# Counting the first 15 bits of a threshold search on a 16-bit copy of the penalties

**Trace summary.** The page is one execution under the profiler, slowest core; times in us unless marked ns, Lnnn a source line. Parts: engine busy times, 40 slices in busy tenths (PEclk is TensorE's granted clock), DMA queues, the critical chain, the costliest instruction groups (busy, mean ns, idle before and its releaser), DMA issues. The chain is left out here.

```text
span 858.1 us, 15898 instructions; the slowest of 8 cores (849.0 to 858.1 us)
## 1 busy us (share of the span) xinstructions
PE 686.8 (80%) x5744; PEld 447.6 (52%) x5744; DVE 518.0 (60%) x1753; ACT 424.5 (49%) x1001; POOL 88.7 (10%) x80
## 2 busy tenths in 40 slices
PE   4958777866479999999999998677699678857885
PEld 2422222213346666666666665256688447734773
DVE  3638999997985655546565562359853346335542
ACT  1029999995236655656656563142100244433542
POOL 1300000004730000000000000000000133103220
PEclk9977777867579999999999999859655578877885
DMA  3100000000000000000000000020000100020000
GB/s 89 46 25 13 13 26 13 25 0 10 1 1 10 2 10 2 10 3 10 11 1 11 1 2 2 0 81 2 4 3 2 30 0 1 1 94 16 1 1 6
DMA packets 11485, 12.40 MB, mean 14 GB/s; under 512 B 3976, under 2 KB 8848, under 8 KB 11408
## 3 DMA queue, kind: packets, MB, share of 16 engines
q1 hardware_dynamic: 11408, 11.39, 4.7%
HBM read 11.25 MB, written 0.13 MB: 13 GB/s over the span
## 5 line engine op out<-in xcount | busy, mean ns | idle before, releaser
L850 ACT ACTIVATE prob<-prob,nmax 128x256 f32<-128x256 f32 (+7 forms) x128 | 98.8, 772 | 93.6 <-DVE nmax L762 93.6
L284 ACT ACTIVATE yT<-pen,cand 128x1024 bf16<-128x1024 f32 (+1 forms) x124 | 114.2, 923 | 0.6
L762 DVE CUSTOM_DVE_ANT_0 prob<-ps,pen 128x256 f32<-128x256 f32 (+7 forms) x128 | 91.2, 753 | 33.4 <-PE ps L666 32.6
L686 PE MATMUL ps<-ident,prob 128*128 128x128 f32 x576 | 84.1, 285 | 16.0 <-ACT pT L862 16.0
L666 PE MATMUL ps<-kT,qT 64*128 64x512 f32 (+3 forms) x384 | 82.6, 544 | 8.8 <-DVE nmax L762 8.5
L702 PE MATMUL ps<-pT,v 128*64 128x128 f32 x1152 | 79.3, 283 | 12.6 <-DVE pT L774 11.4
L702 PEld LDWEIGHTS ps<-pT,v 128*64 128x64 f32 x1152 | 63.6, 140 | 46.8 <-ACT pT L862 25.3
L686 PEld LDWEIGHTS ps<-ident,prob 128*128 128x128 f32 x576 | 62.9, 143 | 37.1 <-ACT pT L862 21.7
L774 DVE COPY pT<-ps 128x128 f32<-128x128 f32 (+3 forms) x96 | 46.9, 489 | 52.1 <-PE ps L686 51.5
L310 DVE TENSOR_SCALAR_CACHE_REDUCE yT<-pen,cand 128x640 bf16<-128x640 f32 (+2 forms) x93 | 62.5, 697 | 0.4
L862 ACT ACTIVATE pT<-ps 128x512 f32<-128x512 f32 (+2 forms) x96 | 51.6, 537 | 6.2 <-PE ps L686 5.5
(11 more groups left out here) (352 smaller groups left out, 1318.8 us busy)
## 6 DMA issues: line engine op xcount, KB each, us to landing
pack<-in_packs SPq DMA_DIRECT2D x9, 256.0 KB, 2.5
wst<-in_qkv_packs SPq DMA_DIRECT2D x8, 192.0 KB, 2.3
wqkv<-in_wqkv SPq DMA_DIRECT2D x2, 768.0 KB, 5.4
srelu<-in_rope SPq DMA_DIRECT2D x2, 512.0 KB, 3.7
w<-in_w SPq DMA_DIRECT2D x2, 341.0 KB, 3.1
xp<-in_x SPq DMA_DIRECT2D x1, 512.0 KB, 4.2
wprojT<-in_wprojT SPq DMA_DIRECT2D x1, 512.0 KB
wo<-in_wo SPq DMA_DIRECT2D x2, 256.0 KB, 6.8
```

The source lines that it names most:

```text
L284: nc.scalar.activation(m.junk[:, joff(t):joff(t) + P * (t + 1)], m.pen[:, t, 0:P * (t + 1)], ACT.Sign, bias=m.candf[:, i:i + 1], scale=-1. ...
L686: ins = nc.tensor.transpose(m.ps[:, GB[g % 3], (k - k0) * P:(k - k0 + 1) * P], m.prob[:, u % 4, k * P:(k + 1) * P], m.ident[:])
L762: nc.vector.tensor_tensor_reduce(m.prob[:, u % 4, 0:w], m.psf[:, score_bank(t, h) * HALF:score_bank(t, h) * HALF + w], m.pen[:, t, 0:w], 1 ...
L850: nc.scalar.activation(m.prob[:, u % 4, 0:w], m.prob[:, u % 4, 0:w], ACT.Exp, bias=m.nmax[:, u % 4:u % 4 + 1], scale=-1.0, accum_out=m.esu ...
```

**Starting point.**

- time, median of 3 runs: 861.99 us (858.54 to 864.87)
- the profiled execution: 859.91 us, its span 858.1 us
- ScalarE counts of the search (L284): 124 instructions, 114.2 us
- VectorE counts of the search (L310): 93 instructions, 62.5 us
- start of an accumulator read of ScalarE to the start of its next count: 0.09 us as a rule (81.00 to 81.09 us)
- from 62.00 to 190.60 us: ScalarE busy 126.16 us, VectorE busy 117.85 us

**Task.**

```python
# per batch row, T = 1024 keys, budget = int(T * 0.2)
penalty = cumulative_sum_over_earlier_queries(relu(att[head 0]))
att = att - penalty
# row i keeps the min(budget - 1, i + 1) smallest penalties (and its own key)
att = where(keep, att, -inf)
y = softmax(att) @ v
# beside it, on the same input: 16 experts and a shared one
y_ffn = (silu(x @ w_gate) * (x @ w_up)) @ w_down, mixed by the top 8 scores
```

**Change tried.** The upper 16 bits of a float32 are a bfloat16. VectorE copies the upper halves of tiles 4, 3 and 1 to `m.high`, a part of the memory of `yT` behind that of the counts' output. For the first 15 bits (30 to 16), where the lower 16 bits of a candidate are zero, it counts on that copy; for the other 16 bits it counts on `pen` as before. ScalarE's counts are as they were.

```diff
-    FIRST_STEPS = 2
+    HIGH_BITS = 15
...
     def dve_start(self, dve):
         nc, m = self.nc, self.m
         n = self.add(nc.vector.memset(m.few[:], float(2 ** (self.BITS - 1))))
+        for t in self.DVE_1 + self.DVE_2:
+            halves = m.pen[:, t, 0:P * (t + 1)].bitcast(BF16).rearrange("p (w two) -> p w two", two=2)
+            n = self.add(nc.vector.tensor_copy(self.high(t), halves[:, :, 1]))
         dve.wait_ge(self.step, n)
...
+    def high(self, t):
+        return self.m.high[:, joff(t):joff(t) + P * (t + 1)]
...
-            n = self.add(nc.vector.tensor_scalar(m.junk[:, joff(t):joff(t) + P * (t + 1)], m.pen[:, t, 0:P * (t + 1)],
+            src = self.high(t) if bit < self.HIGH_BITS else m.pen[:, t, 0:P * (t + 1)]
+            n = self.add(nc.vector.tensor_scalar(m.junk[:, joff(t):joff(t) + P * (t + 1)], src,
                                                  m.candf[:, i:i + 1], 0.0, ALU.is_lt, ALU.add,
                                                  accum_out=m.count[:, i:i + 1]))
...
     m.junk = flat["yT"].bitcast(BF16)
+    m.high = m.junk[:, joff(NT):2 * joff(NT)]
```

**Forecast.** The prediction took ScalarE to bound the threshold search, its 2.44 us of idle time capping the gain. Late candidate -1.2 us and copies +0.2 us sum to -1.0 us: 862.0 becomes 861.0 us, range 857 to 866.

**Effect.** New time over old: 0.9947, so faster.

Over 20 runs of each kernel the median is 858.18 us with the change and 865.5 us without it; the ratio is 0.9947, with a 95% interval of 0.9922 to 0.9971. So the kernel got about 0.5% faster, a little over 4 us, where 1 us (0.1%) was forecast. The profiled execution took 858.18 us and has a span of 856.4 us.

A forecast was written before the change was run, and what follows sets the result against it.

The forecast's parts named there:

- ScalarE sets the pace of the search: Threshold search, some 129 us: ScalarE, not VectorE, is the limit, busy 126.16 of 128.60 us; its instructions stay unchanged.
- its idle time of 2.44 us is the ceiling: Threshold search: less work on VectorE can gain at most ScalarE's total idle time, 2.44 us.
- whether VectorE's counts would take half the time from the 16-bit copy, or the same: VectorE's three counts, first 15 bits: halved, VectorE sheds about 16 of 31 us; if the form does not speed up, nothing.
- a late candidate: Group (6, 5, 2), bits without silu: ScalarE's next count starts after 0.30 us, usually 0.09; 6 x 0.2 = 1.2 us gained.
- the three copies at 2.1 us: Ahead of the first candidates: 1408 elements copied, priced like counts of the same widths; barely hidden, perhaps 0.2 us shows.
- Its sum: Whole kernel: -1.2 us (late candidate) + 0.2 us (copies) = -1.0 us, no change that can be seen.

**Why the forecast of almost no change was right for the search and missed the gain.**

**The main cause.** The gain does not come from the search. It comes from three more VectorE instructions standing ahead of all later stages: they move the later instructions to another place in VectorE's program, and with that the moments at which VectorE stands still for about 0.35 us. Three memsets of one column each in place of the copies, with no copy and no 16-bit count, bring the mean span of the eight cores from 853.3 to 850.2 us, as the change does (850.0 us beside 853.4 us before, and 851.8 us in the runs of the result); the same memsets in the last stage leave it at 853.1 us. The copies alone, with all bits counted in float32, give 850.5 us.

**The forecast held that ScalarE sets the pace of the search, and that its idle time of 2.44 us is the ceiling of what less work on VectorE can give.** Right, and shown from both sides. With VectorE's counts shortened by 9.0 us the search got 0.9 us shorter; with ScalarE's largest count shortened by 6.4 us it got 2.8 us shorter, the rest being taken up by waits for VectorE, which is nearly as busy. The changed kernel's search took 125.7 us on the mean of the cores against 125.9 before.

**It left open whether VectorE's counts would take half the time from the 16-bit copy, or the same.** It was the second: 877, 739 and 474 ns from the 16-bit copy and 877, 740 and 474 ns from float32. The Trainium skill, "SBUF — State Buffer", section "Who interferes with whom", counts the tensor-scalar form that also writes out its accumulator among those that do not enter the two-port modes. The trace agrees: the 640-element count takes 877 ns from either source.

**It took back 1.2 us from a late candidate: 0.2 us in each of six bits in which ScalarE has no silu eviction to do and stands idle for VectorE's new candidate.** This term failed. It presupposed faster counts, the case that the forecast itself had left open, and was yet put into the sum in full; with equal counts the late start remained, 0.31 us after and 0.30 us before. Its size was fair: with VectorE relieved of 9.0 us the search did give 0.9 us. The search's share of the gain was 0 and not 1.2 us.

**It priced the three copies at 2.1 us, barely hidden, with 0.2 us showing.** Mis-sized. The three copies took 1.0 us, half of what the counts that they were priced by take for the same widths, and nothing of it shows. ScalarE's first count started 0.49 us behind the start of its last combT copy, and 0.50 us before the change.

**Its sum turned 862.0 into 861.0 us.** Both terms of that sum came out as nothing, and the step that failed beside them is one not written down, that stages whose instructions do not change keep their times. They did not: the attention went from 323.0 to 322.2 us and the last stretch from 26.5 to 25.5 us, of which 0.4 us is one meeting of the engines (1.60 to 1.17 us). The measured ratio was 0.9947 where 0.9988 was forecast; run again it was 0.9960 (0.9926 to 0.9995). That the time still fell within 1% and inside the range from 857 to 866 us was in part luck: the search gave nothing, and a gain from elsewhere happened to be small.

**What is shown and what is not.** The displacement as the cause is shown by the two placements of the same memsets. A mere shift in time is ruled out: with ScalarE's largest count halved and nothing added, the search was 2.8 us shorter, and the later stages kept their times (attention 322.9 us, last stretch 26.2 us). That VectorE stands still by itself is seen in the rows: with no instruction added ahead it is idle for 0.38 us behind its own instruction in the first iteration of the attention, and for as long after the last meeting of the engines, on all eight cores; with three or twelve added it goes on within 0.04 us at both places. That it waits there for its own instructions is inferred: an instruction load of queue q14 starts 0.6 to 1.0 us after each of these late steps, and both move when instructions are put ahead. The load comes too late to be what VectorE waited for, so it marks the place and does not prove the reason. The Trainium skill, "Runtime: NRT & Kernel Launch", section "Instruction fetch mechanics", says that each engine streams its program in blocks through its own DMA queue and that crossing a block's end is mostly hidden. This fits the few stalls that come through here, at 0.35 us each; no run here measured the fetch alone.

The mean span of the cores fell by 1.5 to 3.4 us. In the profiled executions 0.8 us of that is in the attention and 1 to 2 us in the last stretch. In that stretch only 0.4 us is the stall: at a granted clock of 0.63 to 0.64 it takes 26.9 to 27.0 us before and 26.5 to 26.7 us with three instructions early. The rest comes with the clock, a mean over stretches at 1.2 and at 2.4 GHz. Before the change the last stretch has only two forms, 27 us at 0.64 and 25.2 us at 0.76; with three instructions early 33 of 48 profiled cores show 25.4 us at 0.72 or 23.8 us at 0.84, and these stand on none of the 32 profiled cores without an instruction early. So they come with the displacement, but by which step was not separated. Over the whole span the granted clock is 0.830 to 0.833 in the later runs of these kernels in place of 0.826 to 0.827, and 0.826 in the runs of the result, where the gain was the smaller one.

**What to carry to other kernels.**

When a difference under 1% is measured, first see whether the stage that was changed got shorter; if the traces differ only behind it, put the same number of idle instructions in the same place, and again at the end, before crediting the idea. Count the cost of a form from a row of that very form: a 16-bit source did nothing for a count with an accumulator. On several cores, the mean span over the cores tells apart what the slowest core leaves open: 853.2 and 850.2 us, where the ratio only said 0.9967 to 1.0025. Run it twice all the same: one kernel gave 851.8 us and then 850.0 us.

**What the runs showed of the hardware.**

- VectorE's count with an accumulator takes 877 ns for 640 elements, from float32 and from bfloat16 alike, while a plain copy of 640 elements out of every second 16-bit place took 0.48 us.
- Stalls of 0.35 to 0.38 us of VectorE at fixed places of its program, the same on all eight cores of the four profiled executions without an instruction added early, move when three instructions are put ahead of them. An instruction load of queue q14 starts 0.6 to 1.0 us after such a stall.
- Whether a stall shows depends on what it falls on. In the loop it makes one iteration 37.50 us long in place of 37.15 us; at the first score instruction of an iteration it is made up within it (37.49 and then 36.78 us there, 37.14 and 37.13 us from the fifth score instruction on); with twelve instructions ahead none shows in that part of the loop.
